# A GNN layer with a mixture-of-experts FFN: the router product of a pass placed between experts 5 and 6

## The chip, the cores and the metric

The kernel runs on one core of one Trainium2 chip. The metric is the device time of one launch in microseconds (us), as the median of runs; lower is better.

## The reference

There are 3750 nodes with 256 features and 60000 edges, sorted by target. After a layer norm, every edge's source row is multiplied by the weights of the edge's relation (8 relations, 4 heads), attention over the edges of a target gives weights, and the weighted rows are summed by target. The second half is a mixture of 8 experts with the two best taken for each node. What the change touches is in the second half:

```python
logits = tokens.astype(jnp.float32) @ router_w.astype(jnp.float32).T
probs = jax.nn.softmax(logits, axis=-1)
rw, re = jax.lax.top_k(probs, TOP_K)
if TOP_K > 1:
    rw = rw / jnp.maximum(rw.sum(-1, keepdims=True), 1e-12)
combine = jnp.zeros((N, E), tokens.dtype).at[jnp.arange(N)[:, None], re].set(rw)
out = tokens
for e in range(E):
    h = jax.nn.gelu(tokens @ w1[e] + b1[e], approximate=False)
    y = h @ w2[e] + b2[e]
    out = out + combine[:, e:e + 1] * y
```

## The kernel before

Every engine has its own instruction stream, written out by hand, and semaphores tie the streams together. A front stage (up to about 330 us) computes the feature rows of all nodes and relations and stores them. The main stage then interleaves two kinds of work.

A **chunk** is 24 slots, a slot is 128 edges; there are 22 chunks. GpSimd gathers the rows of a chunk into one of three buffers (G_first, G_second, G_third), two halves of 12 gathers each (L957). VectorE adds the two logits of each edge (eraw, L1323), makes elog of it (L1326), builds the one-hot matrices OH (L1382, four slots at a time) and weights the rows of slots 0 to 15 (L1392). ScalarE weights slots 16 to 23 (32 activations, L1259). TensorE multiplies OH with the rows, one slot after the other, into a bank (psh, L1033; a slot's matmul shows as two in the trace). Where a window of 128 targets ends, a slot opens a new cell in the other bank, and ScalarE copies the finished one to hacc (L1192), behind its weightings. Within chunk c, TensorE also does four small steps for chunk c+1, after slots 6, 12 and 18 and after the last: it transposes elog (L1040), the segment ends (L1046, L1047), brings in the carries (L1053, L1056; this needs ScalarE's exponential L1205, which needs VectorE's down_m), and transposes the weights (L1062). On VectorE, elog of chunk c+1 is the first thing of chunk c, and the OH of slots 8 to 11 comes behind it.

After two of every three chunks a **pass** (`window(r, v)`) may follow: it takes the pair of windows r through the 8 experts and prepares the pair v for the router, here r = v. The first one, v = 0, has no experts to do, and after the last pass a final `window(NV)` does the experts of the last pair. On TensorE, "up e" is the first product of expert e (L1073, into ph), "down e" the second (L1087, into py), in the order up 0, up 1, down 0, up 2, down 1, and so on to up 7, down 6, down 7. Behind down 4 the normalized rows xn2 are transposed into psW (L1116); ScalarE copies them out twice (L1237, L1238); the router product (L1123, into psW again) needs both copies. ScalarE applies gelu to each up (L1227, a pair for each expert) and, behind the pair of expert 7, takes the exponential of the difference of the two best logits (second, L1242), with a table load ahead of it.

On VectorE, `add(e)` adds the rows of expert e, weighted with comb, to xo (L1415, two instructions). It waits for down e. The router steps are the two largest logits (L1483), their difference second (L1484), the indices (L1487), topf and the mask mk (L1488, L1489). The share steps wait for the exponential (L1494 to L1497), then combs (L1499, which TensorE needs in the next pass) and comb (L1501). Most of the small steps are tied by the helper `do`, which waits for each instruction to complete before the next. Down e waits for `add(e-2)`. The sync engine stores xo once `add(7)` is done.

Of the kernel before, what the change touches and what calls it, by code (L numbers as in the profile page):

```python
# [51 lines left out]
def gnn_moe(nc, x, edges, dst, conv_w, attn_l, attn_r, h_bias, router_w, w1, b1, w2, b2, out):  # L52
# [38 lines left out]
    with ExitStack() as ctx:  # L91
# [728 lines left out]
        with ExitStack() as c4:  # L820
# [119 lines left out]
            with nc.Block() as block:  # L940
# [74 lines left out]
                def _(eng):  # L1015
# [51 lines left out]
                    def window(r, v=None, experts=True):  # L1067
                        def up(e):

                            eng.wait_ge(s_ge, r * (2 * X) + 2 * e + 2)  # L1070
                            for hh in range(KD):
                                for k in range(KD):
                                    mm = eng.matmul(ph[e % 2][:, hh * J * P:(hh + 1) * J * P]  # L1073
                                                    .rearrange("p (j n) -> p j n", j=J),
                                                    w1s[:, k, e, hh * P:(hh + 1) * P],
                                                    hacc[:, bass.ds(r * J, J), k * P:(k + 1) * P],
                                                    start=(k == 0), stop=(k == KD - 1))
                            mm.then_inc(s_h, 1)

                        def down(e):  # L1080

                            eng.wait_ge(s_ya, r * YA + 2 * e + (e > 3) + 2)
                            for j in range(J):
                                for hh in range(KD):
                                    if j == 0:
                                        eng.wait_ge(s_ge, r * (2 * X) + 2 * e + hh + 5)
                                    mm = eng.matmul(py[e % 2][:, j * D:(j + 1) * D], hT[:, e % 2, hh, j, :],  # L1087
                                                    w2s[:, hh, e, :], start=(hh == 0), stop=(hh == KD - 1))
                            mm.then_inc(s_y, 1)

                        if experts:
                            up(0)
                        for e in range(X):
                            if experts:
                                if e + 1 < X:
                                    up(e + 1)
                                down(e)

                            if experts and e == 0:
                                eng.wait_ge(s_cm, r + 1)  # L1100
                                for j in range(J):
                                    tr = eng.transpose(psC[:, j, :], combs[:, j, :], ident[:, :])
                                tr.then_inc(s_ct, 1)
                            if experts and e == 1:
                                eng.wait_ge(s_cc, r + 1)
                                for j in range(J):
                                    mm = eng.matmul(psB[:, j, :], cT[:, j, :], b2s[:, :], start=True, stop=True)  # L1107
                                mm.then_inc(s_b2, 1)
                            if v is None:
                                continue  # L1110
                            if e == 4:
                                eng.wait_ge(s_xn2, v + 1)
                                eng.wait_ge(s_ya, r * YA + 4 + 5)
                                for k in range(KD):
                                    for j in range(J):
                                        tr = eng.transpose(psT[:, k, j, :], xn2[:, j, k * P:(k + 1) * P], ident[:, :])  # L1116
                                tr.then_inc(s_pt, 1)
                            if e == 6:

                                eng.wait_ge(s_xt, v * 2 + 2)  # L1120
                                for j in range(J):
                                    for k in range(KD):
                                        mm = eng.matmul(psL[:, j, :], xts[:, k, j, :], rws[:, k, :],  # L1123
                                                        start=(k == 0), stop=(k == KD - 1))
                                mm.then_inc(s_lg, 1)

                    def chunk(c, b, last=False):
# [35 lines left out]
                        if b != DEPTH - 1:  # L1163
                            pairs(eng, done, now & 31, window)
# [5 lines left out]
                    with eng.Fori(0, TURNS) as i:  # L1170
                        for b in range(DEPTH):
                            chunk(i * DEPTH + b, b)
                    chunk(NC - 1, 0, True)
                    last_pairs(eng, done, window)
                    window(NV)

                @block.scalar
# [112 lines left out]
                def _(eng):  # L1290
# [104 lines left out]
                    def window(r, v=None, experts=True):  # L1395
                        m = [0]

                        def do(ins, last=True):
                            ins.then_inc(s_pv, 1)
                            m[0] += 1  # L1400
                            if last:
                                eng.wait_ge(s_pv, v * KW + m[0])
# [3 lines left out]
                        def add(e):  # L1406
                            if not experts:
                                return
                            eng.wait_ge(s_y, r * X + e + 3)
                            for j in range(J):  # L1410
                                acc = xo[:, place, j, :].rearrange("p a d -> p (a d)")

                                if e > 0:
                                    eng.wait_ge(s_ya, r * YA + (9 if e == 2 else 2 * e + j + (e > 1) + 3))
                                eng.scalar_tensor_tensor(acc, py[e % 2][:, j * D:(j + 1) * D],  # L1415
                                                         comb[:, bass.ds(r * J + j, 1), e], acc,
                                                         ALU.mult, ALU.add).then_inc(s_ya, 1)
# [47 lines left out]
                        for j in range(J):  # L1465
# [4 lines left out]
                            else:  # L1470
# [3 lines left out]
                        eng.wait_ge(s_out, v * 16 + 16)  # L1474
                        do(eng.tensor_tensor(xo[:, bass.ds((v + 1) & 1, 1), :, :].rearrange("p a j d -> p (a j) d"),
                                             xr[:, :, :], xn2[:, :, :], ALU.add))
                        for e in range(4, 7):
                            add(e)

                        eng.wait_ge(s_lg, v + 1)  # L1480
# [5 lines left out]
                        for j in range(J):  # L1486
# [2 lines left out]
                        do(eng.tensor_tensor(mk[:, :, :, :],  # L1489
                                             iota_f[:, 0:X].unsqueeze(1).unsqueeze(1).to_broadcast([P, J, 2, X]),  # L1490
                                             topf[:, :, :].unsqueeze(3).to_broadcast([P, J, 2, X]), ALU.is_equal))
                        add(7)
                        eng.wait_ge(s_ex, v + 1)
                        do(eng.tensor_scalar(share[:, :, 0:1], second[:, :, :], 1.0, None, ALU.add))  # L1494
                        do(eng.reciprocal(share[:, :, 0:1], share[:, :, 0:1]))
# [3 lines left out]
                        eng.tensor_tensor(combs[:, :, :], mk[:, :, 0, :], mk[:, :, 1, :], ALU.add).then_inc(s_cm, 1)  # L1499
                        eng.wait_ge(s_cm, v + 2)  # L1500
                        do(eng.tensor_copy(comb[:, bass.ds(v * J + J, J), :], combs[:, :, :]))  # L1501
                        assert m[0] == KW, m

                    def chunk(c, b, i, last=False):
# [37 lines left out]
                        if b != DEPTH - 1:  # L1542
                            pairs(eng, done, (info >> 5) & 31, window)
# [7 lines left out]
                    for i in range(TURNS):  # L1551
                        for b in range(DEPTH):
                            chunk(i * DEPTH + b, b, i)
                    chunk(NC - 1, 0, TURNS, True)
                    last_pairs(eng, done, window)
                    window(NV)
                    eng.wait_ge(s_g, NC * WV)
                    eng.wait_ge(s_ya, (NV + 1) * YA + 4)
# [46 lines left out]
```

## Time and profile before

| | |
|---|---|
| three runs | 1176.94, 1182.69, 1183.79 us |
| median | 1182.69 us |
| profiled execution | 1182.12 us |
| its span | 1180.3 us |
| mean granted TensorE clock | 0.945 of full speed |
| TensorE matmul busy | 1025.8 us, 87% |
| VectorE busy | 785.4 us, 67% |
| GpSimd busy | 596.0 us, 50% |
| ScalarE busy | 494.0 us, 42% |

PE is TensorE's matmuls, PEld its weight loads (which overlap with them), DVE is VectorE, ACT is ScalarE, POOL is GpSimd. Times in rows are microseconds from the start of the span. The number in square brackets at the end of a row is the idle time of the engine ahead of it and what ended it; "issue" means that the profile shows nothing that it waited for.

### The profile page before, as it was taken

How to read it: one execution, taken by the hardware profiler on the slowest of the kernel's cores; microseconds unless marked ns; L12 is line 12 of the kernel's file. 1: busy time of each engine (PE TensorE's matmuls, PEld its weight loads, DVE VectorE, ACT ScalarE, POOL GpSimd, SP SyncE). 2: the span in 40 equal slices, each digit the busy share in tenths (PEclk: the TensorE clock that was granted, in tenths of full speed). 3: DMA queues.
4: the chain of work that ended last, by engine and by line, in shares of the span. 5: the costliest groups of instructions: out<-in, count | busy, mean ns of one | idle time of the engine just before them, and what ended most of it. 6: DMA issues, size and time to landing. Idle time of an engine off the chain costs nothing.

```text
span 1180.3 us, 20772 instructions
## 1 busy us (share of the span) xinstructions
PE 1025.8 (87%) x4654; PEld 752.3 (64%) x4655; DVE 785.4 (67%) x2139; ACT 494.0 (42%) x1472; POOL 596.0 (50%) x610
## 2 busy tenths in 40 slices
PE   7798999996024997999899899989998998999898
PEld 3355455553013685877687687858776886878787
DVE  6947499996057666576766776575767667765552
ACT  5355322222031554345453545353545535353532
POOL 1123000001677777777877577677758776750000
PEclk9899999999566998999899899989999998999999
DMA  8655667674383343344343234333433433380000
GB/s 281 179 176 194 198 234 253 243 258 168 91 262 103 96 121 98 105 115 115 88 121 104 75 94 115 106 83 101 114 92 82 123 99 92 95 99 11 4 11 6
DMA packets 74374, 147.64 MB, mean 125 GB/s; under 512 B 23257, under 2 KB 47999, under 8 KB 70895
## 3 DMA queue, kind: packets, MB, share of 16 engines
q0 software_dynamic: 25664, 71.30, 23.6%
q1 hardware_dynamic: 34127, 42.60, 11.4%
q10 hardware_dynamic: 14432, 31.95, 7.6%
q8 instruction: 66, 1.08, 0.4%
q14 instruction: 85, 0.70, 0.2%
HBM read 105.77 MB, written 40.05 MB: 124 GB/s over the span
## 4 chain that ended last, share of the span: by engine, by line
PE 58%; issue 5%; DVE 4%; POOL 3%; ACT 1%; DMA 1%; DVEq 0%; ACTq 0%; POOLq 0%
PE psh L1033 18%; PE ph L1073 18%; PE py L1087 18%; POOL G_second L957 3%; PE psW L1107 1%; PE psW L1123 1%; DVE xo L1415 1%; DVE G_first L1392 1%; DMA G_second<-node_rows,ir 1%; PE psW L1116 1%; ACT G_second L1259 1%; PE psS L1053 1%; PE psS L1040 0%; DVE elog L1326 0%; DVE eraw L1323 0%
## 5 line engine op out<-in xcount | busy, mean ns | idle before, releaser
L515 PE MATMUL psf<-wsb,xnT 128*128 128x512 f32 x480 | 233.8, 614 | 1.2 <-DMA wsb<-_L_gnn_conv_weights_dram 1.2
L1087 PE MATMUL py<-w2s,hT 128*128 128x256 f32 x960 | 227.8, 380 | 0.0
L1073 PE MATMUL ph<-hacc,w1s 128*128 (+1 forms) x960 | 226.7, 382 | 1.1 <-issue 1.1
L957 POOL DMA_INDIRECT G_third<-node_rows,ir x168 | 195.2, 1162 | 49.9 <-issue 47.9
L1415 DVE SCALAR_TENSOR_TENSOR xo<-py,comb,xo 128x256 f32 (+1 forms) x240 | 105.3, 479 | 171.8 <-PE py L1087 170.0
L1073 PEld LDWEIGHTS ph<-hacc,w1s 128*128 128x128 f32 x960 | 177.9, 190 | 30.2 <-issue 7.2
L1087 PEld LDWEIGHTS py<-w2s,hT 128*128 128x128 f32 x960 | 181.3, 190 | 24.1
L957 POOL DMA_INDIRECT G_second<-node_rows,ir x168 | 171.6, 1021 | 49.4 <-issue 47.4
L957 POOL DMA_INDIRECT G_first<-node_rows,ir x168 | 167.6, 998 | 49.1 <-issue 45.7
L1227 ACT ACTIVATE hT<-ph,b1s 128x256 f32<-128x256 f32 x240 | 100.2, 468 | 219.5 <-PE ph L1073 219.3
L1033 PE MATMUL psh<-G_first,OH 128*128 128x260 f32 x384 | 115.3, 456 | 34.5 <-issue 20.1
L460 ACT COPY fsb<-psf 128x512 f32<-128x512 f32 x120 | 70.2, 585 | 147.5 <-PE psf L515 146.8
L515 PEld LDWEIGHTS psf<-wsb,xnT 128*128 128x128 f32 x480 | 84.2, 193 | 67.1 <-issue 65.0
L1033 PEld LDWEIGHTS psh<-G_first,OH 128*128 128x128 f32 x384 | 82.0, 226 | 61.0 <-issue 47.7
L378 POOL DMA_INDIRECT G_first<-node_rows,ir x24 | 22.7, 948 | 181.0 <-DMA node_rows<-fsb 174.0
L1033 PE MATMUL psh<-G_second,OH 128*128 128x260 f32 x336 | 86.9, 402 | 9.4 <-issue 8.5
L1033 PE MATMUL psh<-G_third,OH 128*128 128x260 f32 x336 | 84.1, 393 | 10.2 <-issue 9.9
L1382 DVE TENSOR_TENSOR OH<-iota_f,dloc 128x512 f32<-128x512 f32 x132 | 86.3, 680 | 0.0
L1033 PEld LDWEIGHTS psh<-G_second,OH 128*128 128x128 f32 x336 | 61.1, 194 | 27.5 <-issue 19.1
L1033 PEld LDWEIGHTS psh<-G_third,OH 128*128 128x128 f32 x336 | 59.9, 189 | 26.7 <-issue 18.8
L1259 ACT ACTIVATE G_first<-G_first 128x64 f32<-128x64 f32 x256 | 61.9, 332 | 1.8 <-DVE hacc L1537 1.8
L1040 PE MATMUL psS<-ident,elog 128*96 128x128 f32 x22 | 7.1, 324 | 57.7 <-DVE elog L1326 57.0
(249 smaller groups left out, 1241.8 us busy)
## 6 DMA issues: line engine op xcount, KB each, us to landing
node_rows<-fsb ACTq DMA_DIRECT2D x24, 1040.0 KB, 4.7
dlb<-slot_targets SPq DMA_DIRECT2D x33, 512.0 KB, 4.2
node_rows<-fsb ACTq DMA_DIRECT2D x5, 1024.0 KB, 6.1
residual_rows<-xt SPq DMA_DIRECT2D x5, 768.0 KB, 4.6
xin<-residual_rows SPq DMA_DIRECT2D x15, 256.0 KB, 3.1
out_dram<-xo SPq DMA_DIRECT2D x14, 256.0 KB
xt<-in_x_dram SPq DMA_DIRECT2D x4, 768.0 KB, 6.3
G_first<-node_rows,ir POOLq DMA_INDIRECT x192
```

Source lines behind the costliest of these rows:

```text
L378: eng.indirect_dma_start(G_first[:, j, :], None, feat_rows, bass.IndirectOffsetOnAxis(ap=ir2[:, j // HALF, j % HALF:j % HALF + 1], axis=0) ...
L460: eng.copy(fsb[:, b, 2 * c:2 * c + 2, 0:D], feature_bank(t, c)[:, :].rearrange("p (r d) -> p r d", r=2)).then_inc(s_fa, 1)
L515: mm = eng.matmul(feature_bank(t, c)[:, :], xnT[:, t % TR, k, :], wsb[:, k, 2 * c:2 * c + 2, :].rearrange("p r d -> p (r d)"), start=(k == ...
L957: eng.indirect_dma_start(G[q // 2][:, q % 2 * HALF + j, :], None, feat_rows, bass.IndirectOffsetOnAxis(ap=ir2[:, q, j:j + 1], axis=0))\
L1033: eng.matmul(bank_of(at), OH[:, j, :], G[b][:, j, :], start=first, stop=final)\
L1053: eng.matmul(psI[:, 2:2 + H], onesr[:, :], downe[:, :], start=True, stop=True)
L1073: mm = eng.matmul(ph[e % 2][:, hh * J * P:(hh + 1) * J * P] .rearrange("p (j n) -> p j n", j=J), w1s[:, k, e, hh * P:(hh + 1) * P], hacc[: ...
L1087: mm = eng.matmul(py[e % 2][:, j * D:(j + 1) * D], hT[:, e % 2, hh, j, :], w2s[:, hh, e, :], start=(hh == 0), stop=(hh == KD - 1))
L1227: eng.activation(hT[:, e % 2, hh, :, :].rearrange("p j n -> p (j n)"), ph[e % 2][:, hh * J * P:(hh + 1) * J * P], ACT.Gelu, bias=b1s[:, e, ...
L1259: ws = eng.activation(G[b][:, j, h * HD:(h + 1) * HD], G[b][:, j, h * HD:(h + 1) * HD], ACT.Copy, scale=G[b][:, j, D + h:D + h + 1])
L1382: eng.tensor_tensor(OH[:, 4 * q:4 * q + 4, :], iota_f[:, :].unsqueeze(1).to_broadcast([P, 4, P]), dloc[:, bass.ds(c * C + 4 * q, 4)].unsqu ...
L1415: eng.scalar_tensor_tensor(acc, py[e % 2][:, j * D:(j + 1) * D], comb[:, bass.ds(r * J + j, 1), e], acc, ALU.mult, ALU.add).then_inc(s_ya, 1)
```

## The change

On TensorE the router product of a pass is issued behind down 5, ahead of up 7, where it was issued behind down 6, ahead of down 7. On VectorE `add(6)` moves from ahead of the router steps to behind them, and `add(7)` from ahead of the share steps to behind comb. No instruction is added or taken away, and every one computes what it did.

```diff
-                            if e == 6:
+                            if e == 5:
 
                                 eng.wait_ge(s_xt, v * 2 + 2)
...
-                        for e in range(4, 7):
+                        for e in range(4, 6):
                             add(e)
 
                         eng.wait_ge(s_lg, v + 1)
...
-                        add(7)
+                        add(6)
                         eng.wait_ge(s_ex, v + 1)
...
                         do(eng.tensor_copy(comb[:, bass.ds(v * J + J, J), :], combs[:, :, :]))
+                        add(7)
                         assert m[0] == KW, m
```

TensorE's order in a pass with experts, from the end of down 5 (the first row) to down 7's first register step, in the kernel before:

```order
L1087 MATMUL py<-w2s,hT 128x256 x3
L1073 MATMUL ph<-hacc,w1s 128x256 x4
L1082 REGISTER_ALU
L1086 REGISTER_ALU
L1087 MATMUL py<-w2s,hT 128x256
L1086 REGISTER_ALU
L1087 MATMUL py<-w2s,hT 128x256 x3
L1120 REGISTER_ALU
L1123 MATMUL psW<-rws,xts 128x8 x4
L1082 REGISTER_ALU
```

and in the changed kernel:

```order
L1087 MATMUL py<-w2s,hT 128x256 x3
L1120 REGISTER_ALU
L1123 MATMUL psW<-rws,xts 128x8 x4
L1073 MATMUL ph<-hacc,w1s 128x256 x4
L1082 REGISTER_ALU
L1086 REGISTER_ALU
L1087 MATMUL py<-w2s,hT 128x256
L1086 REGISTER_ALU
L1087 MATMUL py<-w2s,hT 128x256 x3
L1082 REGISTER_ALU
```

The product (psW) has moved ahead of up 7 (ph) and down 6 (py).

VectorE's order in the same pass, the difference behind `add(5)`, whose second half are the first two rows, up to the first router steps:

```order
 L1415 ISA
 L1415 SCALAR_TENSOR_TENSOR xo<-py,comb,xo 128x256
-L1409 REGISTER_ALU
-L1414 REGISTER_ALU
-L1415 ISA
-L1415 SCALAR_TENSOR_TENSOR xo<-py,comb,xo 128x256
-L1414 REGISTER_ALU
-L1415 ISA
-L1415 SCALAR_TENSOR_TENSOR xo<-py,comb,xo 128x256
 L1481 MEMSET rq 128x2
 L1483 MAX top<-psW 128x8 x2
```

and the difference at the pass's end, from comb to the branch back to the chunks:

```order
 L1501 COPY comb<-combs 128x16
 L1402 REGISTER_ALU
+L1409 REGISTER_ALU
+L1414 REGISTER_ALU
+L1415 ISA
+L1415 SCALAR_TENSOR_TENSOR xo<-py,comb,xo 128x256
+L1414 REGISTER_ALU
+L1415 ISA
+L1415 SCALAR_TENSOR_TENSOR xo<-py,comb,xo 128x256
 L928 REGISTER_ALU
 L925 UNCONDITIONAL_BRANCH
```

One addition leaves the place ahead of the router steps, and one now stands last. Between the two places the row of the addition that stands behind mk reads the same in both kernels; it was that of expert 7 and is that of expert 6.

## Rows read from the trace of the kernel before

**Rows 1.** The page: the last chain's shares by engine.
```profile
PE 58%; issue 5%; DVE 4%; POOL 3%; ACT 1%; DMA 1%; DVEq 0%; ACTq 0%; POOLq 0%
```

**Rows 2.** Who waited for whom: us in total, times, longest us.
```profile
PEld psS L1040 <- DVE elog L1326: 64.4, 17, 47.7
...
ACT downe L1205 <- DVE down_m L1354: 23.9, 17, 5.4
```

**Rows 3.** The chain that ended last, 540 to 564 us: start, us, what.
```profile
542.80 0.79 PE psW L1123 x8
543.59 1.84 PE py L1087 x8
...
547.88 0.27 DVE eraw L1323
...
548.17 0.34 DVE elog L1326
```

**Rows 4.** Timeline of one pass's end: start, us, engine, line, operation, [idle before].
```profile
536.41 0.59 ACT L1238 COPY hacc<-psW 128x512 f32 x1
...
538.97 1.70 PEld L1073 LDWEIGHTS ph<-hacc,w1s 128*128 128x128 f32 x8
...
541.17 0.84 ACT L1227 ACTIVATE hT<-ph,b1s 128x256 f32<-128x256 f32 x2 [2.62 <-PE ph L1073]
...
543.04 0.88 DVE L1415 SCALAR_TENSOR_TENSOR xo<-py,comb,xo 128x256 f32 x2 [2.58 <-PE py L1087]
543.42 1.60 PEld L1087 LDWEIGHTS py<-w2s,hT 128*128 128x128 f32 x8
...
544.31 0.30 ACT L1242 ACTIVATE second<-second,zrow 128x2 f32<-128x2 f32 x1 [1.00 <-DVE second L1484]
...
545.66 0.88 DVE L1415 SCALAR_TENSOR_TENSOR xo<-py,comb,xo 128x256 f32 x2 [0.61 <-PE py L1087]
546.45 0.16 DVE L1494 TENSOR_SCALAR share<-second 128x2 f32<-128x2 f32 x1
...
547.58 0.17 DVE L1501 COPY comb<-combs 128x16 f32 x1
...
548.55 0.12 PEld L1040 LDWEIGHTS psS<-ident,elog 128*96 128x96 f32 x1 [0.47 <-DVE elog L1326]
549.45 0.74 PEld L1033 LDWEIGHTS psh<-G_third,OH 128*128 128x128 f32 x4 [0.78 <-issue]
```

**Rows 5.** Timeline of a chunk that follows no pass: elog, its transpose, slot 7.
```profile
564.78 0.32 DVE L1326 SCALAR_TENSOR_TENSOR elog<-eraw 128x96 f32<-128x96 f32 x1
...
569.29 0.16 PEld L1040 LDWEIGHTS psS<-ident,elog 128*96 128x96 f32 x1
569.54 2.49 PEld L1033 LDWEIGHTS psh<-G_first,OH 128*128 128x128 f32 x12
```

**Rows 6.** Lines 1123, 1242: durations min/median/max in ns, first and last start.
```profile
L1123 PEld LDWEIGHTS psW<-rws,xts x120: 190/192/333, 382.7 to 1145.3; 128*128 128x128 f32 x120
...
L1242 ACT ACT_TABLE_LOAD  x14: 1283/1283/1283, 429.8 to 1144.0; - x14
```

**Rows 7.** The chain that ended last, at 452 us: a gather.
```profile
452.73 4.66 DMA G_second<-node_rows,ir
```

**Rows 8.** Timeline of TensorE and ScalarE in the second half of three chunks.
```profile
508.80 0.70 PE L1033 MATMUL psh<-G_second,OH 128*128 128x260 f32 x2 [0.31 <-ACT hacc L1192]
...
553.56 0.35 ACT L1192 COPY hacc<-psh  x1
554.14 0.30 PEld L1033 LDWEIGHTS psh<-G_third,OH 128*128 128x128 f32 x2 [0.56 <-issue]
...
836.91 0.30 ACT L1205 ACTIVATE downe<-down_m,zrow 1x4 f32<-1x4 f32 x1 [0.15 <-DVE down_m L1354]
```

**Rows 9.** Timeline of ScalarE at the start of a pass.
```profile
580.15 1.28 ACT L1216 ACT_TABLE_LOAD   x1
581.45 0.29 ACT L1216 ACTIVATE warm<-zrow 1x1 f32<-1x1 f32 x1
```

## The prediction

> **What bounds the kernel now.** I read the shares of the chain that ended last first: TensorE holds 58% of it and VectorE 4% [rows 1]. So VectorE's work counts only where TensorE waits for it. The wait table says where [rows 2]: TensorE's weight loads wait 64.4 us, 17 times, for elog, 47.7 us of it once, ahead of the main stage. The rest is the wait behind a pass.
>
> Then one pass end as a chain [rows 3]. Expert 7's rows are done at 543.59+1.84 = 545.43; from there the chain runs through VectorE alone (last addition, share steps, combs, comb, then eraw and elog of the next chunk) to 548.17+0.34 = 548.51. The weight loads show the price [rows 4]: the first seven slots end at 548.08, then come 0.47 us until the transpose of elog (548.55) and 0.78 us until slot 7, although slot 7 needs nothing of VectorE. In a chunk that no pass precedes, elog is ready early, and slot 7 follows 0.09 us behind the transpose's load [rows 5]. So about 1.1 us (0.47+0.78-0.09) stands open behind such a pass, and slot 7 comes 549.45-548.51 = 0.94 us behind elog: if TensorE had run ahead of its own work, elog earlier by x moves slot 7 earlier by x, up to 1.1.
>
> **TensorE in the pass.** No matmul is added or removed. The product takes 0.79 us in the chain [rows 3] at either place. Up 7 and down 6 come 0.79 us later, down 7 at its old time. The product needs ScalarE's two copies, done at 536.41+0.59 = 537.00, and its new place begins at 538.97, where up 7's loads stood [rows 4]: no wait, with 1.97 us to spare. ScalarE's pair for expert 7 ends 0.79 later, at 541.17+0.84+0.79 = 542.80; down 7 starts at 543.42, still 0.6 us behind it. Cost within the pass: 0. If that cover went, TensorE would stop there; the bound from above is the 0.78 us of a restart, once per pass.
>
> **VectorE in the pass** (its rows are all in [rows 4]). The product is done about 1 us behind 538.97, and VectorE has then just finished addition 5, so the router steps follow at once, in time in which it was idle (2.58 us ahead of addition 6). They fitted between 543.92 and 545.66 with 0.61 us of idle, so they take 1.13 us and are over long before addition 6. What is queued behind the new place of the product's wait is addition 6; it waits for expert rows anyway. Down 7 does not wait for it (it waits for addition 5).
> Addition 6 starts 0.79 later, at 543.83. The exponential: ScalarE's table load ended at 544.31-1.00 = 543.31; now it ends 0.79 later, at 544.10, and the exponential 0.30 behind it, at 544.41, since second is long ready. The first share step came 0.79 us behind the start of the addition ahead of it (545.66 to 546.45), so it stands at 544.62. From there to comb's end it took 546.45 to 547.58+0.17 = 547.75, 1.30 us: comb ends at 545.92. Addition 7 comes then; its rows were usable at 545.66, so they no longer hold it. For the semaphore and the address registers ahead of it I take 0.25 (from comb's end to eraw, with a register step and a branch between, it took 0.13; a down needs 0.23 from its end to the addition, 545.43 to 545.66): 546.17. Its 0.88 us end at 547.05, and eraw starts there in place of 547.88. VectorE leaves the pass **0.83 us earlier**, bounds 0.75 and 0.95. No DMA moves. The store of the output waits for addition 7, which ends some 0.5 us later than before; its buffer is wanted in the second pass from then, so nothing waits.
>
> **Which passes turn it into time.** The product's loads are 120, eight for each of 15 windows [rows 6], and 14 of them have a table load ahead of the exponential, which are those with experts. The one without experts has no additions to step around: 0. Behind the last (1144.0) no chunk comes but the final expert window, which needs nothing of the moved steps in time: 0. Behind the first (429.8) TensorE soon waits for a gather, 452.73 to 457.39 [rows 7]: whatever is won before it is lost there, 0. Twelve are left.
> In two of them ScalarE is the next to be late: slot 16 opens a cell and needs a copy that ScalarE makes only behind its 32 weightings. The copy ended at 553.56+0.35 = 553.91 and TensorE's load followed at 554.14; in the chunk before, the trace has TensorE wait for the copy until 508.80 [rows 8]. ScalarE leaves the pass 0.19 us earlier (exponential at 544.12 instead of 544.31). So these two give 0.19 each. In the other ten the trace shows no such wait on a copy. There the next thing on ScalarE's side is the exponential of the rescale (L1205). It waited for VectorE in 17 of 22 chunks [rows 2], in the ten by 0.15 us at the least [rows 8], so it moves with VectorE for the most part. There 0.83 goes through, nearly whole.
> Sum: 10 x 0.83 + 2 x 0.19 = 8.7 us. The profiled execution took 1182.1 us (span 1180.3 and 1.8 around it), 0.6 below the shown median. 1182.1 - 8.7 = **1173.4 us**, 0.7% faster. From above: 13 passes x 0.95 = 12.4, 1169.8. From below: 0.19 x 12.
>
> **Rivals.**
> Half the gain, since TensorE's sequencer has not run ahead: slot 7's branch is worked through only once the transpose has been executed. Then the 0.78 gap stays and the bare stall goes: 10 x 0.47 + 2 x 0.19 = 5.1, 1177.0 us. Against it: the 0.09 us of rows 5, where elog was ready at 564.78+0.32 = 565.10, 4.2 us ahead of its transpose; for it: no row shows how it is with a lead of half a microsecond.
> The Trainium skill ("TensorE: Matmul & The Clock Gate", Architectural detail: the array is 16× 32×32, not 1× 128×128) gives TensorE a queue of 64 instructions. By that the sequencer has long come to the elog wait, and the whole 0.83 goes through; the 0.09 us of rows 5 agree with it.
>
> ScalarE takes the place of VectorE everywhere: its weightings start when ScalarE has left the pass. If copies and rescale bound all twelve chunks, 12 x 0.19 = 2.3, 1179.8 us. For it: the two chunks of rows 8; against it the wait of L1205 for VectorE in the rest.
>
> Slower: the table switch. In rows 4 the exponential stands 1.00 us behind the end of the load. The trace puts that to second, but it might belong to the load. It was hidden behind the router steps; now the exponential is the later of the two. It would end at 544.10+1.00+0.30 = 545.40, the shares begin at 545.45 in place of 544.62, and eraw comes at 547.88, as before: the decisive point is 1.0 us of such dead time. ScalarE would leave the pass 0.79 later, and the two ScalarE-bound chunks would each lose it: +1.6 us, 1183.7 us. Against it: at a pass's start the first activation follows its load by 0.02 us (580.15+1.28 = 581.43, then 581.45) [rows 9].
> The Trainium skill ("ScalarE: Activation LUTs", What ACT_TABLE_LOAD costs) gives a switch 1.28 us of load and about 1.38 us of drain, 2.66 in all. By it the exponential would end at 542.80+2.66+0.30 = 545.76, VectorE leave about 0.3 us later than before, and the time be, as an estimate, 10 x 0.3 + 2 x 1.15 = 5 us more, some 1187 us. The trace agrees with the load's 1.28 us and not with a drain behind it [rows 9].
>
> **How the numbers follow.** Full shift 0.60, half 0.15, ScalarE-bound 0.15, table switch 0.10. A measurement of this kernel tells about 1% from no change (the three times before spread over 0.6%); 1% is 11.8 us. The forecast and its rivals lie within it; faster by over 1% needs nearly all of the upper bound, or spread: 0.19. Slower by over 1% needs the last rival and more, or spread: 0.05. The range takes the upper bound with 1.3 us of spread below it, and the ScalarE-bound case with 1.7 above: 1168.5 to 1181.5.
>
> **What would show it.** Right: loads of the product directly behind down 5, with no idle ahead; the router steps ended before addition 6 starts; comb ahead of addition 7; eraw about 0.8 us earlier relative to down 7; the 0.47 us stall ahead of the elog transpose gone in ten chunks, slot 7 within 0.4 us of it; the elog wait smaller by 5 us or more. Wrong: idle ahead of down 7; the exponential ending after addition 6; a gap of about 0.8 us behind the transpose in every chunk (half the gain); new idle ahead of slot 16 or L1053 on copies and rescale (ScalarE-bound); or longer waits for gathers later than 457 us.

## The result, and the profile after

The changed kernel takes 1173.0 us in the median of 6 runs (1168.9 to 1173.6) against 1181.9 us for the kernel before in the 6 runs that belong to the comparison: a ratio of 0.9928, with a 95% interval of 0.9908 to 0.9947. The forecast was 1173.4 us. Two later comparisons gave 0.9909 (0.9893 to 0.9925) and 0.9915 (0.9896 to 0.9934). So the change is worth 9 to 11 us, about 0.8%.

The profiled execution took 1171.73 us (span 1169.9), 10.4 us less than that of before. In the page, the shares of the chain that ended last, which answer to [rows 1]:

```profile
PE 63%; issue 4%; POOL 2%; DVE 2%; ACT 1%; DMA 0%; ACTq 0%; DVEq 0%; POOLq 0%
```

TensorE gained 5 points and VectorE lost 2. The table of waits (us in total, times, longest), which answers to [rows 2]:

```profile
PEld psS L1040 <- DVE elog L1326: 57.0, 4, 47.7
...
ACT downe L1205 <- DVE down_m L1354: 32.1, 17, 5.2
```

The wait for elog fell from 64.4 us in 17 times to 57.0 in 4. The other side of it: ScalarE's exponential of the rescale waits for VectorE longer than before (32.1 us after 23.9), so VectorE did not hand the bound to ScalarE there.

The timeline of the same pass's end, which answers to [rows 4] (one instruction or group to a row: start, us, engine, line, operation, idle before):

```profile
536.80 1.08 PEld L1123 LDWEIGHTS psW<-rws,xts 128*128 128x128 f32 x8
537.80 1.60 PEld L1073 LDWEIGHTS ph<-hacc,w1s 128*128 128x128 f32 x8
539.42 3.43 PEld L1087 LDWEIGHTS py<-w2s,hT 128*128 128x128 f32 x16
542.88 3.04 PEld L1033 LDWEIGHTS psh<-G_third,OH 128*128 128x128 f32 x14
545.94 0.12 PEld L1040 LDWEIGHTS psS<-ident,elog 128*96 128x96 f32 x1
546.50 0.74 PEld L1033 LDWEIGHTS psh<-G_third,OH 128*128 128x128 f32 x4 [0.43 <-issue]
```

```profile
539.20 0.19 DVE L1489 TENSOR_TENSOR mk<-iota_f,topf 128x32 f32<-128x32 f32 x1
541.76 0.88 DVE L1415 SCALAR_TENSOR_TENSOR xo<-py,comb,xo 128x256 f32 x2 [2.37 <-PE py L1087]
542.55 0.16 DVE L1494 TENSOR_SCALAR share<-second 128x2 f32<-128x2 f32 x1
...
543.68 0.17 DVE L1501 COPY comb<-combs 128x16 f32 x1
544.18 0.88 DVE L1415 SCALAR_TENSOR_TENSOR xo<-py,comb,xo 128x256 f32 x2 [0.32 <-DVE comb L1501]
544.97 0.25 DVE L1323 TENSOR_TENSOR eraw<-G_first,er_all 128x96 f32<-128x96 f32 x1
545.25 0.33 DVE L1326 SCALAR_TENSOR_TENSOR elog<-eraw 128x96 f32<-128x96 f32 x1
```

```profile
540.75 1.28 ACT L1242 ACT_TABLE_LOAD   x1
542.05 0.29 ACT L1242 ACTIVATE second<-second,zrow 128x2 f32<-128x2 f32 x1
542.25 0.28 ACT L1199 CAST bkc<-brkt 96x129 f32 x1
...
542.61 7.74 ACT L1259 ACTIVATE G_third<-G_third 128x64 f32<-128x64 f32 x32
550.26 0.35 ACT L1192 COPY hacc<-psh  x1
```

TensorE shows no idle time from the product to the elog transpose: product, up 7, down 6 and down 7 stand end to end, and the first slots behind them. The 0.47 us ahead of the transpose are gone, and slot 7 stands 546.50-545.58 = 0.92 us behind the end of elog, as before (0.94). On VectorE the router steps are over 2.37 us ahead of addition 6, and addition 7 is last. On ScalarE the exponential follows its load without a wait, and the first cast of the next chunk follows that at once.

To compare passes, I measure everything from the start of slot 0 of the next chunk, the row that follows down 7: 545.04 in the kernel before (543.42+1.60 in [rows 4], and 0.02), 542.88 here. Eraw stood at +2.84 and stands at +2.09: VectorE leaves 0.75 us earlier, and over the twelve passes 0.52 to 1.07, 0.76 in the mean. ScalarE's first cast, in the kernel before

```profile
545.54 0.30 ACT L1199 CAST bkc<-brkt 96x129 f32 x1 [0.93 <-issue]
```

stood at +0.50 and stands at -0.63: 1.13 us earlier (1.10 to 1.60 over the twelve passes).

### The profile page after: what moved, and what is told of

It reads as the page before. It is cut to its first block, busy times and chain, and to the rows that moved or that the text cites. A ratio compares the mean times of both kernels' runs of the same rounds, so it can differ in the third digit from the quotient of the medians.

```text
span 1169.9 us, 20772 instructions
## 1 busy us (share of the span) xinstructions
PE 1019.7 (87%) x4654; PEld 749.9 (64%) x4655; DVE 785.1 (67%) x2139; ACT 493.0 (42%) x1472; POOL 597.0 (51%) x610
## 4 chain that ended last, share of the span: by engine, by line
PE 63%; issue 4%; POOL 2%; DVE 2%; ACT 1%; DMA 0%; ACTq 0%; DVEq 0%; POOLq 0%
PE psh L1033 22%; PE ph L1073 18%; PE py L1087 18%; POOL G_second L957 2%; PE psW L1107 1%; PE psW L1123 1%; DVE G_first L1392 1%; PE psW L1116 1%; PE psS L1053 1%; ACT G_second L1259 1%; PE psW L1102 0%; PE psS L1040 0%; DMA G_second<-node_rows,ir 0%; ACT G_first L1211 0%; PE psS L1056 0%
## 5 line engine op out<-in xcount | busy, mean ns | idle before, releaser
L1087 PE MATMUL py<-w2s,hT 128*128 128x256 f32 x960 | 224.4, 379 | 0.0
L1033 PE MATMUL psh<-G_first,OH 128*128 128x260 f32 x384 | 112.8, 447 | 36.3 <-issue 29.2
L1033 PEld LDWEIGHTS psh<-G_first,OH 128*128 128x128 f32 x384 | 79.6, 220 | 62.5 <-issue 49.9
```

Source lines behind the costliest of these rows:

```text
L1033: eng.matmul(bank_of(at), OH[:, j, :], G[b][:, j, :], start=first, stop=final)\
```

## The experiments

All were compared with the kernel before on the chip on which they ran. Times are medians.

| kernel | us | before, same chip | ratio (95% interval) |
|---|---|---|---|
| e1_after_again | 1170.7 | 1182.0 | 0.9909 (0.9893 to 0.9925) |
| e2_product_only | 1191.4 | 1182.0 | 1.0077 (1.0057 to 1.0098) |
| e3_additions_only | 1189.1 | 1182.0 | 1.0056 (1.0035 to 1.0078) |
| e4_add7_last_only | 1175.1 | 1182.0 | 0.9951 (0.9933 to 0.9968) |
| e5_add7_back | 1181.3 | 1181.0 | 1.0001 (0.9985 to 1.0016) |
| e6_scalar_late | 1179.6 | 1181.0 | 0.9985 (0.9967 to 1.0004) |
| e7_vector_delay | 1176.1 | 1181.0 | 0.9967 (0.9950 to 0.9984) |
| e8_elog_early | 1166.3 | 1181.0 | 0.9884 (0.9864 to 0.9903) |
| e9_after_third | 1172.0 | 1183.1 | 0.9915 (0.9896 to 0.9934) |
| e10_scalar_late_again | 1179.4 | 1183.1 | 0.9969 (0.9953 to 0.9984) |
| e11_scalar_as_before | 1172.5 | 1183.1 | 0.9915 (0.9891 to 0.9939) |
| e12_before_elog_early | 1176.4 | 1183.1 | 0.9947 (0.9927 to 0.9966) |

Theory 1 was the prediction's: what TensorE waits for behind a pass is elog, and slot 7 follows elog by a fixed time. The rivals were that only a part of the shift counts, and that ScalarE's exit decides.

**The parts of the change.** First the whole again, as the level.

> The changed kernel once more, on the same chip as the next three. Theory 1 (the end of VectorE's work in a pass decides when slot 7 of the next chunk starts): ratio to before 0.991 to 0.995. It gives the level against which the halves of the change are read.

Measured 0.9909, a hair beyond what was expected. Then the product alone:

```diff
-                            if e == 6:
+                            if e == 5:
```

> Only TensorE's product moves; VectorE's order is that of before. Addition 6 comes 0.79 us later and the router steps behind it too, so the difference of the two best is ready near 545.1 instead of 544.27 on the scale of the pass at 543 us, mk ends 0.8 us later and pushes addition 7 by about 0.25 us. Theory 1: 10 x 0.25 on VectorE's side and up to 2 x 0.8 on ScalarE's: 2.5 to 4 us slower than before, ratio 1.002 to 1.0035. Rival (the product's earlier place helps by itself): ratio below 0.998.

Measured 9.4 us slower than before: the sign of theory 1, at more than twice its price. VectorE's timeline of this kernel shows one part of what the price left out:

```profile
544.07 0.88 DVE L1415 SCALAR_TENSOR_TENSOR xo<-py,comb,xo 128x256 f32 x2 [3.47 <-PE py L1087]
...
545.85 0.19 DVE L1489 TENSOR_TENSOR mk<-iota_f,topf 128x32 f32<-128x32 f32 x1
546.36 0.88 DVE L1415 SCALAR_TENSOR_TENSOR xo<-py,comb,xo 128x256 f32 x2 [0.32 <-DVE mk L1489]
...
548.90 0.32 DVE L1326 SCALAR_TENSOR_TENSOR elog<-eraw 128x96 f32<-128x96 f32 x1
```

Slot 0 starts at 545.18. Elog stands at +3.72 instead of +3.13, 0.59 later where I had worked out 0.25. Addition 6 comes 0.89 later against slot 0, not 0.79, and an addition that follows a small step starts 0.32 us behind its end, a gap that I had not put in. In other passes elog is up to 0.94 later. From slot 0 to the next chunk or pass, the twelve chunks together are 11.5 us longer in this profile. ScalarE leaves late as well: its first cast is 0.89 to 0.91 us later against slot 0 in all twelve passes, and no run parts the two delays here.

The additions alone:

```diff
-                        for e in range(4, 7):
+                        for e in range(4, 6):
...
-                        add(7)
+                        add(6)
...
+                        add(7)
```

> Only VectorE's order is changed; the product keeps its old place. Then addition 6 stands behind router steps that end at 545.05 though its rows were there at 543.04; the shares begin near 545.9, addition 7 near 547.4, eraw near 548.3 instead of 547.88. Theory 1: 12 x 0.4 = 5 us slower than before, ratio 1.003 to 1.005. Rival (the order of VectorE alone brings the gain, addition 7 at the end being the point): ratio 0.993 to 0.997.

Measured 7.2 us slower, ratio 1.0056, a little more than the 1.003 to 1.005 expected. Each half of the change alone is a loss, and together they are a gain: the additions need the product early, and the product pays nothing unless addition 6 steps behind the router steps. And one third of it alone, addition 7 behind comb, with all else as before:

```diff
-                        add(7)
                         eng.wait_ge(s_ex, v + 1)
...
+                        add(7)
```

> Product and addition 6 as before, only addition 7 goes behind comb. The shares begin near 545.1 instead of 546.45, comb ends near 546.4, addition 7 runs near 546.6 to 547.5, eraw near 547.5 instead of 547.88: 0.4 us earlier. ScalarE's exit is unchanged, since the exponential still waits. Theory 1: 10 x 0.4 = 4 us faster, ratio 0.996 to 0.998. Rival (nothing is won without the earlier product): ratio 0.999 to 1.001.

Measured 6.9 us faster, ratio 0.9951, where 0.996 to 0.998 was expected; its rows give 4.9 us in the twelve chunks. Its timeline, VectorE and then TensorE's loads (slot 0 at 544.11):

```profile
543.89 0.19 DVE L1489 TENSOR_TENSOR mk<-iota_f,topf 128x32 f32<-128x32 f32 x1
544.11 0.17 DVE L1493 TENSOR_SCALAR share<-second 128x2 f32<-128x2 f32 x1
...
545.78 0.88 DVE L1415 SCALAR_TENSOR_TENSOR xo<-py,comb,xo 128x256 f32 x2 [0.32 <-DVE comb L1500]
...
546.86 0.33 DVE L1326 SCALAR_TENSOR_TENSOR elog<-eraw 128x96 f32<-128x96 f32 x1
```

```profile
547.24 0.12 PEld L1040 LDWEIGHTS psS<-ident,elog 128*96 128x96 f32 x1
548.09 0.74 PEld L1033 LDWEIGHTS psh<-G_third,OH 128*128 128x128 f32 x4 [0.73 <-issue]
```

Elog at +2.75, 0.38 earlier than before: the idle 0.61 us ahead of addition 7 [rows 4] is what this kernel fills. In this comparison it is three fifths of the whole gain, for one moved line. ScalarE's first cast keeps its place here (+0.50 in this pass), the two chunks that ScalarE held are not shorter (0.01 and 0.07 us longer), and the other ten are 5.0 us shorter in sum: VectorE's exit pays there without ScalarE's.

**VectorE's exit against ScalarE's.** The profile after showed ScalarE out of the pass 1.1 to 1.6 us earlier, where I had forecast 0.19. So the gain might be ScalarE's. One kernel gives VectorE's exit back and keeps ScalarE's:

```diff
                         add(6)
+                        add(7)
                         eng.wait_ge(s_ex, v + 1)
...
-                        add(7)
```

> The changed kernel with addition 7 back ahead of the shares: VectorE leaves the pass as in the kernel before (eraw at its old time), ScalarE leaves it as early as in the changed kernel (its first cast of the chunk 1.1 to 1.4 us earlier than before). Theory 1 (VectorE's exit pays in ten chunks, ScalarE's only in two): 0 to 2 us faster than before, ratio 0.998 to 1.000. Rival (ScalarE's earlier exit is what pays): ratio 0.992 to 0.995.

Measured 1.0001 (0.9985 to 1.0016): ScalarE's exit alone gains nothing that shows. In its rows the two chunks that ScalarE held are 0.65 and 0.95 us shorter, and the others about as before. The other kernel gives ScalarE's exit back and keeps VectorE's:

```diff
+                                if experts:
+                                    eng.wait_ge(s_ya, r * YA + 4 + YA - 2)
```

> The changed kernel, but ScalarE waits behind its exponential until addition 6 is done, so that its first cast of the next chunk comes about as late as before (0.5 to 0.9 us behind slot 0 instead of 0.63 ahead of it). VectorE is untouched. Theory 1: only the two chunks lose in which slot 16 waits for ScalarE's copy, 2 x 1.1 = 2.2 us slower than the changed kernel, ratio to before 0.993 to 0.996. Rival (ScalarE's exit pays in all chunks): the gain is gone, ratio 0.999 to 1.001.

Measured 0.9985, which theory 1 did not allow, and which looks like the rival. But its timeline has ScalarE's first cast at 548.24, 1.00 us behind slot 0 (547.24). Over the twelve passes that is 0.02 to 0.72 us later than in the kernel before, mostly 0.2 to 0.5:

```profile
547.24 3.04 PEld L1033 LDWEIGHTS psh<-G_third,OH 128*128 128x128 f32 x14
...
546.41 0.30 ACT L1242 ACTIVATE second<-second,zrow 128x2 f32<-128x2 f32 x1
548.24 0.30 ACT L1199 CAST bkc<-brkt 96x129 f32 x1 [1.53 <-issue]
```

So the edit overshot, and I ran it again beside one with a wait that ends 0.44 us earlier, and the changed kernel, on one chip.

> The changed kernel once more, so that the next two can be read against it on the same chip: ratio to before 0.990 to 0.994.

Measured 0.9915.

> The kernel in which ScalarE waits for both halves of addition 6, unchanged, beside the changed kernel on one chip. Its rows put ScalarE's first cast at 1.0 us behind slot 0 in every pass, 0.2 to 0.5 later than before. Theory 2 (formed from those rows: a chunk is held by the later of the two exits, and ScalarE's holds more than two chunks once it is later than in the kernel before): 5 to 9 us slower than the changed kernel, ratio to before 0.996 to 1.000. Rival (the earlier figure was spread): 2 to 3 us slower than the changed kernel, 0.993 to 0.995.

```diff
-                                    eng.wait_ge(s_ya, r * YA + 4 + YA - 2)
+                                    eng.wait_ge(s_ya, r * YA + 4 + YA - 3)
```

> The same, but ScalarE waits for the first half of addition 6 only, about 0.44 us less, so that its first cast comes where it came in the kernel before (0.5 to 0.8 us behind slot 0) while VectorE leaves as early as in the changed kernel. Theory 2: the two ScalarE-bound chunks lose 1.2 us each and few others anything, 2.5 to 4 us slower than the changed kernel, ratio to before 0.994 to 0.997. Rival (ScalarE's exit holds all chunks as soon as it is where it was): ratio to before 0.998 to 1.000.

The late one: 7.4 us slower than the changed kernel, as theory 2 had it. The one with ScalarE near where it was before: 0.5 us, ratio 0.9915. Its first cast stands at +0.59 to +0.62; that is 0.11 to 0.12 us later than in the kernel before in five of the twelve passes and 0.18 to 0.36 earlier in the other seven. Of the five later ones four are among the ten chunks, and two of these are 0.03 and 0.26 us shorter and two 0.45 and 0.02 longer than in e9_after_third. That refutes the rival. The 0.5 us is also less than the 2.5 to 4 us that I expected: the ratio's interval ends at 0.9939, just short of the 0.994 expected, and against e9_after_third, with an interval of its own, 2.5 us are not excluded. Its rows do show the two chunks (slot 0 at 498.08): slot 16 stops for 1.38 us,

```profile
507.30 0.30 PEld L1033 LDWEIGHTS psh<-G_second,OH 128*128 128x128 f32 x2 [1.38 <-issue]
```

where the changed kernel on the same chip (e9_after_third, slot 0 at 499.03) has, in the same chunk,

```profile
506.99 0.30 PEld L1033 LDWEIGHTS psh<-G_second,OH 128*128 128x128 f32 x2 [0.21 <-issue]
```

so slot 16 stands at +9.22 and +7.96. From slot 0 to the next pass or chunk the two are 1.33 and 1.13 us longer than in e9_after_third. The other ten are at most 0.45 us longer than there, and in sum shorter. In e10_scalar_late_again the two are 1.68 and 2.04 us longer than in e9_after_third, and the other ten 1.7 in sum. So ScalarE's exit counts in two chunks. That a later one costs something in the others too is what the 1.7 us point to, but single chunks of one kernel differ by up to 1.1 us between profiles, so it is not shown.

**Does every bit of delay count?** One more instruction on VectorE, behind addition 7:

```diff
                         add(7)
+                        if experts:
+                            eng.tensor_tensor(xr[:, :, :], xr[:, :, :], xn2[:, :, :], ALU.add)
```

> The changed kernel with one more VectorE instruction of about 0.69 us (a sum of a tile that is not needed any more) behind addition 7, ahead of eraw. Theory 1 (slot 7 follows elog by a fixed 0.9 us, so every bit of delay goes through): 12 x 0.69 = 8.3 us slower than the changed kernel, ratio to before 0.998 to 1.001. Rival (only the part that ends behind slot 6 counts): 12 x 0.34 = 4 us, ratio to before 0.995 to 0.997.

Measured 0.9967 (0.9950 to 0.9984): inside the rival's range, with an interval that just reaches theory 1's. As a cost it lies between the two: the changed kernel was not in this comparison, but against its three ratios (0.9928, 0.9909, 0.9915) it is 5 to 7 us, where the rival had 4 and theory 1 had 8.3. The rows (slot 0 at 542.71):

```profile
545.70 0.33 DVE L1326 SCALAR_TENSOR_TENSOR elog<-eraw 128x96 f32<-128x96 f32 x1
...
546.08 0.12 PEld L1040 LDWEIGHTS psS<-ident,elog 128*96 128x96 f32 x1 [0.33 <-DVE elog L1326]
546.94 0.74 PEld L1033 LDWEIGHTS psh<-G_third,OH 128*128 128x128 f32 x4 [0.74 <-issue]
```

The instruction costs 0.62 of delay, not 0.69 (elog at +2.99 after +2.37), and slot 7 moves from +3.62 to +4.23, by all of it (over the twelve chunks 0.62 to 0.64 in the mean, by the profile of the changed kernel that it is set against), although only 0.33 us are booked as a stall ahead of the transpose. By the end of the chunk a part is gone in some chunks: the sum over the twelve, from slot 0 to the next pass or chunk, is 5.8 us against e1_after_again, where 12 x 0.62 = 7.4 would be all. So theory 1 holds at slot 7, and of its price a fifth is made good behind it.

**Elog earlier still.** If elog is what slot 7 waits for, its place in VectorE's order should pay by itself. In the changed kernel, eraw and elog go ahead of addition 7 (`tail` is handed down from the chunk to the pass, and issued in the other branch where no pass runs):

```diff
+                        if tail is not None:
+                            tail()
                         add(7)
...
-                        if not last:
+                        if not last and b == 0:
                             logits(*ahead)
...
-                            pairs(eng, done, (info >> 5) & 31, window)
+                            pairs(eng, done, (info >> 5) & 31, window,
+                                  None if last else lambda: logits(c + 2, (b + 2) % DEPTH, i + (b + 2) // DEPTH))
```

> The changed kernel with eraw and elog of the next chunk issued behind comb, ahead of addition 7 (and in the other branch where no pass runs), about 1 us earlier. In the changed kernel slot 7 still starts 0.43 us behind the transpose of elog. Theory 1: that gap shrinks to 0.1 or 0.2, 12 x 0.3 = 3.5 us faster than the changed kernel, ratio to before 0.988 to 0.992. Rival (the one-hot matrices of slots 8 to 11, which still follow addition 7, are late at once): as the changed kernel, with the idle time ahead of slot 8 instead.

Measured 1166.3 us, 0.9884, as expected. The changed kernel was not in this comparison; against its three ratios (0.9909 to 0.9928) this is 0.0025 to 0.0044 less, 3 to 5 us, though the intervals of two of them overlap with its own. Rows of VectorE and of TensorE's loads (slot 0 at 1072.80):

```profile
1074.11 0.32 DVE L1330 SCALAR_TENSOR_TENSOR elog<-eraw 128x96 f32<-128x96 f32 x1
1074.40 0.88 DVE L1419 SCALAR_TENSOR_TENSOR xo<-py,comb,xo 128x256 f32 x2
...
1075.86 0.13 PEld L1044 LDWEIGHTS psS<-ident,elog 128*96 128x96 f32 x1
1076.08 0.96 PEld L1037 LDWEIGHTS psh<-G_third,OH 128*128 128x128 f32 x5
```

Elog is ready 1.43 us ahead of its transpose, and slot 7 follows the transpose's load by 0.09 us, as in [rows 5]. The gap ahead of addition 7 is gone too, since eraw and elog stand in it. The same in the kernel before, with elog behind mk, ahead of addition 7:

> The kernel before, product and additions at their old places, but eraw and elog of the next chunk are issued behind mk, ahead of addition 7, in 0.61 us in which VectorE waited for expert rows (and in the other branch where no pass runs). VectorE's exit stays at its old time and loses the 0.5 us of elog behind it. Theory (what TensorE waited for is elog, then the matrices of slots 8 to 11): slot 7 no longer waits, slot 8 starts about 0.6 us earlier than before: 10 x 0.6 = 6 us faster than before, the two ScalarE-bound chunks unchanged, ratio 0.993 to 0.997. Rival (only the whole exit of VectorE counts, elog's place does not): ratio 0.999 to 1.001.

Measured 0.9947, as expected, 6.7 us faster than before with product and additions 4 to 7 in their old places; its rows give 4.1 us in the twelve chunks. Its rows (slot 0 at 1083.67):

```profile
1083.97 0.33 DVE L1330 SCALAR_TENSOR_TENSOR elog<-eraw 128x96 f32<-128x96 f32 x1
...
1086.71 0.69 DVE L1386 TENSOR_TENSOR OH<-iota_f,dloc 128x512 f32<-128x512 f32 x1 [0.32 <-PE psh L1037]
...
1086.74 0.13 PEld L1044 LDWEIGHTS psS<-ident,elog 128*96 128x96 f32 x1
1086.96 0.30 PEld L1037 LDWEIGHTS psh<-G_third,OH 128*128 128x128 f32 x2
1087.53 0.30 PEld L1037 LDWEIGHTS psh<-G_third,OH 128*128 128x128 f32 x2 [0.27 <-issue]
```

Slot 7 starts at +3.29, where the same chunk of the kernel before had it at +4.37; slot 8 starts at +3.86, an interruption later, for the matrices of slots 8 to 11 still come late, at +3.04.

## Why the prediction was right, and where it was not

The place of the gain was right: it is the stop of TensorE for elog behind a pass, at the next chunk's slot 7, and it is won by VectorE leaving earlier. Moving the delay by hand moves slot 7 by all of it (e7_vector_delay), elog moved ahead of addition 7 pays in either kernel (e8_elog_early, e12_before_elog_early), VectorE's exit pays with ScalarE's unchanged (e4_add7_last_only), and ScalarE put back to within 0.12 us of its old exit, or somewhat ahead of it, leaves the gain (e11_scalar_as_before). By steps:

- TensorE within the pass, cost 0: right. No idle ahead of the product, up 7 or down 7.
- VectorE's exit, 0.83 us earlier: it was 0.75. Three terms were off by under 0.1 each. Addition 6 came 0.88 later against slot 0, not 0.79 (the product's weight loads hold the line 1.00 us, from 542.42 to 543.42 in the trace of before, and not the 0.79 of the chain; the group of loads behind them is 0.1 shorter than the others). The gap ahead of addition 7 was 0.33 and not 0.25. And eraw overlaps the end of the addition by 0.09, as the share step does.
- The restart: right. Slot 7 kept its 0.92 us behind elog, so the whole shift went through, not only the bare stall of 0.47. The rival of half the gain falls. The Trainium skill ("TensorE: Matmul & The Clock Gate", Architectural detail: the array is 16× 32×32, not 1× 128×128) gives TensorE a queue of 64 instructions, from which the prediction had the whole shift go through; the 0.92 us agree with that. One sign was too narrow: slot 7 was to come within 0.4 us of the transpose, and in the profile after it came 0.23 to 0.68 us behind the end of its load, over 0.4 in seven of the ten chunks.
- Twelve passes: right. The pass at 430 us gave nothing. Slot 0 behind it was 0.68 us earlier than before, a lead from ahead of this pass's end, and slot 0 behind the next pass 0.73: VectorE still waited 5.15 us for the gather in between (eraw at 456.67), as expected.
- Ten chunks with 0.83 each, 8.3 us: measured from slot 0 to the next pass or chunk, 7.2 us in the profile after, and 6.9 and 6.8 in the other two of the changed kernel, 0.70 a chunk.
- ScalarE's exit, 0.19 us earlier, and so 0.19 in each of two chunks: **this step failed**. It was 1.10 to 1.60, and the two chunks gave 1.45 and 1.32 us (1.3 and 1.2, 1.45 and 1.3 in the other two profiles). I moved the exponential and kept the 0.93 us that lay between its end and the first cast in the trace of before. I take that time to be ScalarE's sequencer at branches and the load of a value behind the released wait (e6_scalar_late brings it back with a wait of its own, as 1.53 us); once the exponential no longer waits, that work lies beside the table load, and the cast follows at once. That is my reading; the profile books the time to nothing. In these two chunks both exits count: with ScalarE's alone (e5_add7_back) they gave 0.65 and 0.95, with VectorE's alone (e4_add7_last_only) nothing. The two misses, +2.4 us here and -1.1 to -1.5 in the ten chunks, have opposite signs, so the total stayed close, 8.7 forecast and 9 to 11 measured. That they nearly cancel is luck.
- The table switch as a cause of dead time: refuted. In 14 passes the exponential follows the end of its load by 0.02 us or less, with 0 us of wait (the only wait left, 2.5 us, is that of the pass without experts). The Trainium skill ("ScalarE: Activation LUTs", What ACT_TABLE_LOAD costs) has 1.28 us for the load and about 1.38 us of drain; the trace agrees with the first, and has none of the second behind the load or ahead of it (0.02 us between the gelu and the load).
- ScalarE-bound everywhere: refuted for the exit as it was (e11_scalar_as_before). With a later one most of the gain goes (e10_scalar_late_again), but its rows put two thirds of the cost into the same two chunks.

What stays open is why the late ScalarE of e10 costs 7.4 us when its rows sum to 5.4, and why e11 shows 0.5 us in the medians where its rows show 2.5 in two chunks. Both differences are within the intervals of the comparisons.

## What to carry to other kernels

An engine's exit from a stage is set by what stands last in its order, so put there what nobody waits for, and ahead of it what another engine needs next; in this kernel that was elog. Its place alone gave 6.7 us in the kernel before, where the whole reordering of the router gave 9 to 11, and it gave some 3 to 5 us on top of the reordering. A reordering of two engines has to be tried as one: the product's move alone was slower by 9.4 us and the additions' alone by 7.2, though a part of the latter, addition 7 behind comb, was faster by 6.9. And when a wait goes away, look at the control work behind it (branches, value loads): it may have been paid behind the wait, and goes with it.

## What the runs showed of the hardware

- A sequencer that runs ahead is worth more than the stall that the profile books. TensorE's slot 7 came 0.65 to 1.0 us behind the end of elog, by the chunk, and within 0.1 us alike in the kernels before and after, as long as elog was ready at most 0.37 us ahead of the transpose's load. In the 12 chunks of e8_elog_early, with 1.07 to 1.43 us of lead, and in those of e12_before_elog_early, with 2.2 to 2.45, it came 0.09 us behind the transpose's load. Between the two no run lies.
- ScalarE's first cast behind a pass came 0.91 to 1.26 us behind the end of the exponential when the exponential had waited, and overlapped with it when it had not. With a wait placed after the exponential it came 1.1 us behind it when the wait was for the first half of addition 6 (e11_scalar_as_before) and 1.5 to 1.75 when it was for both (e10_scalar_late_again).
- The front stage, which no experiment touched, put the first slot behind the first pass with experts anywhere from 431.3 to 436.3 us in the 14 profiles. Single profiles of this kernel are therefore best compared from a common event on, not by their spans.
